# Layers 0 and 1 of a graph network: the mish chain in one PSUM bank, turned attributes in one bank, layer 1's scans first

## The diff under test

The reciprocal r, the product t = w r, the product m = t y and the scan's input, before in two SBUF buffers each for r, t and m (the scan read m), now all lie in one single PSUM bank, written in place. So the reciprocal of a unit now waits for the scan of the unit before it, where it waited for the first product of two units before. The two products are tensor_tensor in place of scalar_tensor_tensor with a factor of 1. The turned attributes of layer 1, before one bank for each of two slots, are two halves of one bank, and TensorE turns a unit's attributes only after both scans of the unit before it. In VectorE's list of parts layer 1's scans stand first in a step in place of last.

```diff
--- before.py
+++ after.py
@@ -1526,8 +1526,8 @@
                 attr = sb("e0_attr", [32, RING, CH], F32, ctx)
                 keep0 = sb("e0_keep", [P, RING, CH], BF16, ctx)
                 y = sb("e0_y", [P, RING, CH], F32, ctx)
-                cap, u, w, log, r, t, m, scan = (sb("e0_" + n, [P, 2, CH], F32, ctx) for n in
-                                                 ("cap", "u", "w", "log", "r", "t", "m", "scan"))
+                cap, u, w, log, scan = (sb("e0_" + n, [P, 2, CH], F32, ctx) for n in ("cap", "u", "w", "log", "scan"))
+                mish_p = bank("e0_mish", ctx, P, CH)
                 rows0 = sb("e0_rows", [P, 2, 2, TPC, D], F32, ctx)
                 z = [bank(f"e0_z{s}", ctx, P, CH) for s in range(2)]
                 back0 = [bank(f"e0_back{s}", ctx, P, TPC, P) for s in range(2)]
@@ -1540,7 +1540,8 @@
                 sums = sb("e1_sum", [P, 2, W], F32, ctx)
                 tops = sb("e1_top", [P, 2, W], F32, ctx)
                 rows1 = sb("e1_rows", [P, 2, J, 2, 2 * DE], F32, ctx)
-                flat = [bank(f"e1_flat{s}", ctx, P, W) for s in range(2)]
+                flats = bank("e1_flats", ctx, P, 2, W)
+                flat = [flats[:, s, :] for s in range(2)]
                 back1 = [bank(f"e1_back{s}", ctx, P, 4, P) for s in range(2)]
 
                 zero = sb("e0_zero", [P, PER * QW], F32, ctx)
@@ -1619,8 +1620,8 @@
                     @block.tensor
                     def _(pe):
                         def turn_in(un):
-                            wait(pe, summed, un.n - 1)
-                            wait(pe, topped, un.n - 1)
+                            wait(pe, summed, un.n)
+                            wait(pe, topped, un.n)
                             wait(pe, sided, un.n + 1)
                             hold(pe)
                             for q in range(2):
@@ -1710,8 +1711,8 @@
                             wait(act, r_made, un.n - 1)
                             act.activation(log[:, un.p], w[:, un.p], ACT.Ln, bias=two_col[:, :]).then_inc(log_made, 1)
                             wait(act, log_made, un.n + 1)
-                            wait(act, t_made, un.n - 1)
-                            act.activation(r[:, un.p], log[:, un.p], ACT.Exp, scale=-1.0).then_inc(r_made, 1)
+                            wait(act, scanned, un.n)
+                            act.activation(mish_p, log[:, un.p], ACT.Exp, scale=-1.0).then_inc(r_made, 1)
 
                         def expo(un):
                             wait(act, cap_made, un.n + 1)
@@ -1740,16 +1741,15 @@
                         def mish(un):
                             wait(dve, r_made, un.n + 1)
                             wait(dve, w_made, un.n + 1)
-                            dve.scalar_tensor_tensor(t[:, un.p], w[:, un.p], 1.0, r[:, un.p], ALU.mult, ALU.mult).then_inc(t_made, 1)
+                            dve.tensor_tensor(mish_p, w[:, un.p], mish_p, ALU.mult).then_inc(t_made, 1)
                             wait(dve, t_made, un.n + 1)
                             wait(dve, y_made, un.n + 1)
-                            wait(dve, scanned, un.n - 1)
-                            dve.scalar_tensor_tensor(m[:, un.p], t[:, un.p], 1.0, y[:, un.s], ALU.mult, ALU.mult).then_inc(m_made, 1)
+                            dve.tensor_tensor(mish_p, mish_p, y[:, un.s], ALU.mult).then_inc(m_made, 1)
                             wait(dve, m_made, un.n + 1)
                             wait(dve, in_keep0[un.s], un.landed(1))
                             wait(dve, scanned, un.n)
                             wait(dve, flipped0, un.n - 1)
-                            dve.tensor_tensor_scan(scan[:, un.p], keep0[:, un.s], m[:, un.p],
+                            dve.tensor_tensor_scan(scan[:, un.p], keep0[:, un.s], mish_p,
                                                    0.0 if un.first else scan[:, 1 - un.p, CH - 1:CH],
                                                    ALU.mult, ALU.add).then_inc(scanned, 1)
 
@@ -1769,7 +1769,7 @@
                             dve.tensor_tensor_scan(tops[:, un.p], fresh[:, un.p], flat[un.p],
                                                    -BIG if un.first else tops[:, 1 - un.p, W - 1:W],
                                                    ALU.add, ALU.max).then_inc(topped, 1)
-                        pipeline(dve, [(square, 2), (bound, 1), (mish, 3), (layer1, 1)], UNITS, RING)
+                        pipeline(dve, [(layer1, 1), (square, 2), (bound, 1), (mish, 3)], UNITS, RING)
                         dve.wait_ge(ids_made, UNITS * 2)
```

## The program it belongs to

```python
def mish(x):
    return x * jnp.tanh(jax.nn.softplus(x))
# layer 0, per edge, 64 features
edge_feat = mish(jnp.take(nodes, senders, axis=0) + edges @ We_kernel + We_bias)
aggr = jax.ops.segment_sum(edge_feat, receivers, num_segments=num_nodes)
# layer 1, per edge, 32 features, by source
seg_sum = jax.ops.segment_sum(edge_attr, row, num_segments=N)
seg_max = jax.ops.segment_max(edge_attr, row, num_segments=N)
```

## Baseline

| what | value |
|---|---|
| time of the profiled execution, and its span | 5016.45 us, 5014.7 us |
| this stage, first to last bias of a unit (L1706) | 1328.5 to 2264.8 us, 101 units |
| GpSimd gathers of this stage (L1583) | x707, mean 1035 ns, idle before them 237.5 us |
| GpSimd gathers of layer 3's edge stage (L2052) | x808, mean 953 ns |
| VectorE busy in 1640 to 1950 us | 168.76 of 310.00 us |
| ScalarE busy in 1640 to 1950 us | 151.92 us |
| GpSimd busy in 1640 to 1950 us | 239.32 us |
| granted TensorE clock in 1328 to 1640, 1640 to 1950, 1950 to 2265 us | 0.64, 0.54, 0.56 |
| VectorE tensor_tensor of layer 3, SBUF and PSUM into SBUF (L2150) | median 679 ns |

### Profiler output for the unedited kernel

The page is one execution under the profiler, slowest core; times in us unless marked ns, Lnnn a source line. Parts: engine busy times, 40 slices in busy tenths (PEclk is TensorE's granted clock), DMA queues, the critical chain, the costliest instruction groups (busy, mean ns, idle before and its releaser), DMA issues. The chain is left out here.

```text
span 5014.7 us, 79536 instructions
## 1 busy us (share of the span) xinstructions
PE 3148.3 (63%) x16421; PEld 2450.8 (49%) x16421; DVE 3218.2 (64%) x8135; ACT 1620.8 (32%) x4109; POOL 3468.1 (69%) x3443
## 2 busy tenths in 40 slices
PE   3355555555355555556588888888857565666666
PEld 2255454555233333334478788788845233343333
DVE  8666666666355555557555565555647688888885
ACT  7311111111244444444222222222213344444442
POOL 6677777777677777774477666666623677777773
PEclk9999999999955555555577777777765889988986
DMA  2133333333466676671466666666621566666662
GB/s 55 45 76 75 74 75 75 76 74 76 115 205 209 207 211 206 206 209 49 153 239 232 230 235 224 235 229 229 237 82 41 155 183 183 183 183 180 184 181 74
DMA packets 666451, 775.94 MB, mean 155 GB/s; under 512 B 259392, under 2 KB 529587, under 8 KB 666388
## 3 DMA queue, kind: packets, MB, share of 16 engines
q1 hardware_dynamic: 404340, 454.83, 29.6%
q0 software_dynamic: 111360, 133.32, 11.6%
q10 hardware_dynamic: 150688, 187.09, 10.3%
HBM read 428.34 MB, written 346.54 MB: 155 GB/s over the span
## 5 line engine op out<-in xcount | busy, mean ns | idle before, releaser
L1839 POOL DMA_INDIRECT e_feats<-n_tab,e_idx x808 | 815.9, 1010 | 377.7 <-issue 230.3
L652 POOL DMA_INDIRECT rec_s<-r_rec,r_place_i x808 | 827.4, 1024 | 246.9 <-issue 224.3
L2052 POOL DMA_INDIRECT e_bg<-b_tab,e_idx x808 | 770.2, 953 | 257.9 <-issue 218.5
L1583 POOL DMA_INDIRECT e_x<-in_x,e_idx x707 | 731.9, 1035 | 237.5 <-issue 212.7
L614 PE MATMUL r_got<-r_seen,r_hot_t 128*128 128x25 f32 x1616 | 379.7, 388 | 452.4 <-issue 316.8
L614 PEld LDWEIGHTS r_got<-r_seen,r_hot_t 128*128 128x128 f32 x1616 | 359.9, 328 | 468.5 <-issue 324.6
L1903 PE MATMUL e_qp<-e_qg,e_same 128*128 128x194 f32 x1616 | 499.6, 495 | 41.6 <-DVE e_same L1970 41.1
L1903 PEld LDWEIGHTS e_qp<-e_qg,e_same 128*128 128x128 f32 x1616 | 468.8, 311 | 42.3 <-issue 42.3
L556 DVE SCALAR_TENSOR_TENSOR r_junk<-r_row,key,consts 128x128 bf16<-128x128 int32 x808 | 237.7, 349 | 345.3 <-DMA r_row<-in_src_flat 345.3
L1637 PE MATMUL e_z<-e_attr,e_we 32*128 32x512 f32 x202 | 205.3, 1117 | 278.0 <-DMA e_x<-in_x,e_idx 159.7
L2092 PE MATMUL e_z<-e_h,e_w 128*128 128x512 f32 x404 | 259.2, 727 | 187.8 <-ACT e_h L2112 187.8
(11 more groups left out here) (370 smaller groups left out, 7031.2 us busy)
## 6 DMA issues: line engine op xcount, KB each, us to landing
run<-e_rows ACTq DMA_DIRECT2D x404, 256.0 KB
run<-e_rows ACTq DMA_DIRECT2D x101, 784.0 KB, 5.8
q_rows<-e_zero SPq DMA_DIRECT2D x101, 776.0 KB
e_qg<-q_rows SPq DMA_DIRECT2D x101, 776.0 KB, 4.3
r_row<-in_src_flat SPq DMA_DIRECT2D x202, 256.0 KB
a_rows<-e_zero SPq DMA_DIRECT2D x101, 512.0 KB
e_ag<-a_rows SPq DMA_DIRECT2D x202, 256.0 KB, 3.8
e_dst<-dst_keys SPq DMA_DIRECT2D x101, 256.0 KB
```

What stands on the lines that cost most here:

```text
L652: pool.indirect_dma_start(rec_s, bass.IndirectOffsetOnAxis(place_i[:, ch.s, t:t + 1], 0), rec[:, ch.s, t, :], None).then_inc(sent[ch.s], 16)
L1583: pool.indirect_dma_start(sent_x[:, un.s, q, h, :], None, a["x"], bass.IndirectOffsetOnAxis(idx[:, un.s, h, q:q + 1], 0)).then_inc(got[un. ...
L1839: pool.indirect_dma_start(feats[:, un.s, t, 0:D], None, n_tab, bass.IndirectOffsetOnAxis(idx[:, un.at(four), t:t + 1], 0)).then_inc(got[un ...
L2052: pool.indirect_dma_start(b_g[:, ch.s, t, :], None, b_tab, bass.IndirectOffsetOnAxis(idx[:, ch.s, t:t + 1], 0)).then_inc(got[ch.s], 16)
```

## Expected

The prediction took the single bank's circle of waits to bound the changed stage at 9.15 us a unit, 0.2 less than before; 101 x 0.2 = 20 us less gave 4985 us, range 4948 to 5018.

## On the chip

Slower: a run takes 4.1% more time than it did.

The kernel after the change takes 5211.25 us (median of 4 runs, 5206.64 to 5215.66), against 5007.41 us before: ratio 1.0406, 95% interval 1.0388 to 1.0424. It is about 204 us slower.

What follows compares the result with a forecast made beforehand.

Steps and rivals of the forecast that it cites:

- GpSimd's gathers set the pace of 9.36 us a unit before: Stage before the change: seven gathers a unit at 1035 ns, 0.3 us between them, 9.35 us a unit.
- a scan which reads PSUM frees the gathers: Scan at L1752: input from PSUM frees GpSimd to about 8.77 us a unit, 59 us less over 101 units.
- the single bank makes a circle through reciprocal, attributes, z, bias, bound, products and scan: Changed stage: reciprocal waits for the previous unit's scan; circle of 9.0 to 9.7 us, taken as 9.15 a unit.
- layer 1's scans could move one unit earlier at no cost: VectorE's step: layer 1's scans move behind attributes already turned; with VectorE about half idle, this costs nothing.
- The strongest way to slower that was named: Circle keeps the second unit's delays: 9.6 us a unit, 0.25 above before, 5031 us; slower overall had chance 0.17.
- The size of the circle without that wait: Single-bank circle: 9.15 us a unit from 9.0 to 9.7, 0.2 less than before, 20 us over 101 units.
- the plain multiplications in PSUM cost about the same: VectorE's two products: tensor_tensor with a PSUM operand has median 679 ns in layer 3, against 0.67 to 0.69 us.

## Afterwards

### Why the prediction was wrong

The main cause of the 204 us is a circle of waits that takes two parts of the change together. Layer 1's scan of a unit may not overwrite its buffer of sums before TensorE has turned the unit of two steps ago out, and TensorE does so only behind the newest unit's z. With layer 1's scans first in VectorE's step, that wait lies ahead of the bound, both products and the main scan. With one bank, the reciprocal waits for that main scan, and ScalarE moves the attributes, behind which the next z stands on TensorE, only after the reciprocal. With TensorE's turning out moved ahead of z, and nothing else altered, the kernel took 5005.85 us (ratio to the kernel before 1.0004, 0.9994 to 1.0013) in place of 5211.25. The order alone took 5017.72 us, the banks with the old order 5020.85 us.

- That GpSimd's gathers set the pace of 9.36 us a unit before: right. Seven gathers at 1035 ns and 0.3 us between give 9.35.
- That a scan which reads PSUM frees the gathers: right, but only part of it, and worth nothing in the changed kernel. Of 560 gathers between 1400 and 2150 us before the change 122 took more than 0.97 us: 54 had begun during the main scan (32.6 us more than undisturbed ones, in all), 56 during one of the two products, which then had both inputs in SBUF too (16.4 us), 9 during the bound (1.8 us). After the change 2 of 467 did. The mean fell to 947 ns, against 953 forecast, but GpSimd then waited 246.3 us of the stage for buffers that TensorE frees.
- That the single bank makes a circle through reciprocal, attributes, z, bias, bound, products and scan: right; it is what the units run at. Its other segments came close to the forecast: 1.59 us from the reciprocal to the turning in (1.59), 3.16 us from z to the bias (3.12). From the bound to the end of the main scan it was 3.26 us, within the 3.06 and 3.42 of the two units read before.
- **The step that failed:** that layer 1's scans could move one unit earlier at no cost, "behind attributes that are turned by then; with VectorE about half idle this costs nothing". Only one of their waits was looked at. The attributes are turned in time (1810.0 us in the unit shown), but the scan stands until 1814.00, 0.10 us after the turning out of an older unit. The bound starts 2.79 us after the bias, where it started after 0.72 us in a unit of the kernel before from which the circle was added up. That 2.07 us on a circle of 9.3 gives 11.4; the trace has 11.33, against 9.36 before, so about 197 us over 100 units. The strongest way to slower that was named, late handovers in the circle at 5031 us, was another mechanism and 180 us short.
- The size of the circle without that wait was also set low: 9.15 us were taken from a span of 9.0 to 9.7, on the ground that a delay seen in one unit came from a long gather and would become rare. With the turning out moved the units ran at 9.36 us, so that kernel gained nothing, where 20 us were forecast. The delay stayed though the long gathers were mostly gone (54 of 571): from bias to the end of the main scan it was 3.94 us on average between 1400 and 2200 us, against 3.97 before the change. What causes it is open.
- In this kernel the gathers' gain came out only where the reciprocal did not wait for the scan: with the reciprocal back in SBUF and all else kept, the kernel took 4969.57 us (ratio 0.9938, 0.9922 to 0.9955), 8.99 us a unit.
- That the plain multiplications in PSUM cost about the same: right, 0.68 and 0.70 us against 0.68 and 0.69.

### What to carry to other kernels

When a part moves within an engine's in-order step, list every wait of that part, the one for the free output buffer too, and where its releaser stands in the releasing engine's own order; a half idle engine is no protection, since one wait at the head of the step delays all that follows. When buffers are merged, write down the circle of waits that closes and walk it once with the new order: here the order alone cost 0.2%, the banks alone 0.4%, and both together 4%. A wait booked as "issue" can still have a releaser: compare its end with the last instruction of each engine whose semaphore it reads.

### What the runs showed of the hardware

A gather that starts while VectorE runs an instruction with two SBUF inputs does not get on until that instruction is done. An undisturbed gather takes 0.94 us. Between 1400 and 2150 us of the traces of all six kernels 502 of 3292 gathers took more than 0.97. Of these, 493 had begun during one of five VectorE instructions, and each ended 0.75 to 0.83 us after that instruction's end: the main scan, the first or the second product, and w where their inputs lie in SBUF, and the bound, which reads one SBUF tensor and writes another. The longest delays, up to 0.96 us, are those behind the main scan, the longest of the five (1.28 us). With the order alone:

```profile
1802.02 0.69 DVE L1747 SCALAR_TENSOR_TENSOR e_m<-e_t,e_y 128x512 f32<-128x512 f32 x1
...
1802.17 1.35 POOL L1583 DMA_INDIRECT e_x<-in_x,e_idx  x1 [0.30 <-issue]
...
1802.94 1.28 DVE L1752 TENSOR_TENSOR_SCAN e_scan<-e_keep,e_scan,e_m 128x512 f32<-128x512 bf16 x1 [0.23 <-DVE e_m L1747]
...
1803.84 1.14 POOL L1583 DMA_INDIRECT e_x<-in_x,e_idx  x1 [0.30 <-issue]
...
1805.28 0.94 POOL L1583 DMA_INDIRECT e_x<-in_x,e_idx  x1 [0.30 <-issue]
```

The gather of 1802.17 ends at 1803.52, 0.81 us after the second product (1802.71), though the scan is running by then; the gather of 1803.84 ends at 1804.98, 0.76 us after the scan (1804.22). So it counts what runs when the gather starts, not how much the two overlap. Gathers that began in the scan's first 0.1 us ran through as well (11 in the kernel before, mean 0.945 us).

With its input in PSUM the main scan holds no gather up, and takes as long as before (medians 1280 and 1284 ns). Of the gathers that began during the scan, between 0.15 us after its start and 0.2 us before its end, 53 of 54 took more than 0.97 us in the kernel before and 57 of 61 with the order alone. In the four kernels with the scan's input in PSUM none of 268 did; the longest took 0.947.

The Trainium skill, SBUF — State Buffer, section "Who interferes with whom", says that a VectorE instruction with two SBUF inputs contends with a GpSimd instruction that reads SBUF, and that one with at most one SBUF input, outside the 2-port modes, does not. The traces agree for this scan: none of those 268 gathers is long with one input in SBUF, and 110 of 115 are with both. The section also calls the shared pair of ports an exclusive lock. The traces agree with that as well, since the delayed gathers end at a fixed distance behind the VectorE instruction.

With the reciprocal back in SBUF the gathers had a mean of 977 ns, 30 more than after the change, though the scan's input is in PSUM. Of 585 gathers 58 had begun during w and were 14.2 us longer in all, 23 during the bound (5.1 us), and no gather began during the first product, which reads both inputs from SBUF again. After the change only 2 gathers began during w and none during the bound.
